# Ones multiplied by TensorE at stage boundaries, channel sums taken in two parts, and another rotation of the x buffers

### What does this kernel compute?

```python
# x: (4, 384, 128, 128) f32
x = x + _L0_conv_ref(_gn(x), ...)   # channel layernorm, 1x1 conv to q, k, v, depthwise 3x3,
                                    # channel attention of 8 heads (softmax of q k^T over pixels),
                                    # out = attn @ v, channel layernorm
x = x + _L1_conv_ref(_gn(x), ...)   # mean and max over pixels -> gate -> a 7x7 kernel per channel:
    x_w = gelu(x_avg @ w_avg.T + b_avg + x_max @ w_max.T + b_max)
    xr = (x_w[:, :, None] * w_mix[None]).reshape(b, c, 7, 7)
    Gx = sqrt(sum(xr * xr, axis=(2, 3))); Nx = Gx / (Gx.mean(axis=1) + EPS)
    kern = gamma * (xr * Nx) + beta  # depthwise 7x7 convolution of the normalised x
# _gn: mean and variance over groups of 12 channels and all pixels
```

### What was edited?

`busy` multiplies ones by ones into a PSUM bank whose content is not read: 25 times before the last part of the first group sums, 9 after the first `stats`, 14 after `rk_ready`, 27 before the second group sums, and 5, 3 and 6 between the small steps after them. The channel sums of the first two of three channel chunks are made before the last third of the blocks has come. In the serial part VectorE's operations are in another order, and the third and fourth diagonal matrices are made apart. `x2` keeps ten places in rotation up to tile 19 and five after it.

```diff
+BUSY_START, BUSY_END = 25, 27
+X_ALL, X_KEPT = X_SLOTS + X_EARLY, X_SLOTS + 1
         def x_slot(T):
-            return T if T < X_SLOTS + X_EARLY else (T - X_EARLY) % X_SLOTS
+            return T % X_ALL if T < 2 * X_ALL else (T - 2 * X_ALL) % X_KEPT
+
+        def freed_for(T):
+            return T + X_ALL if T < X_ALL + X_KEPT else T + X_KEPT if T >= 2 * X_ALL else T2
...
-                    if done < X_SLOTS:
-                        load_x2(done + X_SLOTS + X_EARLY)
-                    elif done >= X_SLOTS + X_EARLY:
-                        load_x2(done + X_SLOTS)
+                    if freed_for(done) < T2:
+                        load_x2(freed_for(done))
                     for v in range(1, NY):
-                        if done == (OUT_Y * v + WIN_Y - PAD - 1) // ROWS_T:
+                        if done == max(2 * X_ALL, (OUT_Y * v + WIN_Y - PAD - 1) // ROWS_T):
...
+            def busy(bank, count):
+                for _ in range(count):
+                    mm(ps[:, bank, 0:P], ones[:], ones[:], start=True, stop=True)
...
-            group_sums(1)
+            pe.wait_ge(par_in, 16 * 7)
+            pe.wait_ge(gst_ready, 1)
+            group_sums(range(G - 1))
+            pe.wait_ge(gn_used, GN_BLOCKS - 2)
+            busy(7, BUSY_START)
+            pe.wait_ge(gst_ready, 2)
+            group_sums([G - 1]).then_inc(gsum_ready, 1)
...
             stats(0, 0)
+            busy(7, 9)
...
             ins.then_inc(rk_ready, 1)
+            busy(5, 14)
...
-            group_sums(2)
+            pe.wait_ge(mean_o_copied, T2)
+            pe.wait_ge(bn_done, T2 - 1)
+            busy(6, BUSY_END)
+            pe.wait_ge(gst_ready, 3)
+            group_sums(range(G)).then_inc(gsum_ready, 1)
+            busy(1, 5)
...
             ins.then_inc(gxm_ready, 1)
-            rows(2)
+            busy(1, 3)
+            rows(2, (2,))
+            rows(3, (3,))
+            busy(1, 6)
...
+            def chunk_sums(lo, hi):
+                dve.wait_ge(gn_used, GN_LOADS * hi)
+                for g in range(lo, hi):
+                    ins = V.bn_aggr(gn_st[:, g, 0, :], gnb[:, g].rearrange("p t s -> p (t s)"))
+                then(ins)
...
+            chunk_sums(0, G - 1)
             moments(range(2 * GN_BLOCKS // 3, GN_BLOCKS))
             dve.wait_ge(par_in, 16 * 7)
-            dve.wait_ge(gn_used, GN_BLOCKS)
-            for g in range(G):
-                ins = V.bn_aggr(gn_st[:, g, 0, :], gnb[:, g].rearrange("p t s -> p (t s)"))
-            then(ins)
+            chunk_sums(G - 1, G)
...
+            then(V.tensor_tensor(const_w, nb2_x, l1s[:, 2].unsqueeze(2), ALU.mult))
...
             dve.wait_ge(mean_row_ready, 1)
+            # w_r and beta_r (three operations) here; they stood after diagonals(2)
             dve.wait_ge(gate_ready, 1)
...
+            then(V.tensor_tensor(sv, l1v[:, 7], mrow[:, 1:2].broadcast_to([P, G, B]), ALU.mult))
+            diagonal(2).then_inc(spread_set, 1)
+            then(V.tensor_tensor(const2, sv, const_w, ALU.mult))
+            then(V.tensor_tensor(const2, const2, const_b, ALU.add))
+            diagonal(3).then_inc(spread_set, 1)
-            diagonals(2).then_inc(spread_set, 1)
```

More of the change, by code:

```diff
@@ L606, in _ @@
             sp.wait_ge(batch_done, 1)
-            for T in range(T2 - X_SLOTS, T2):
+            for T in range(T2 - X_KEPT, T2):
                 sp.wait_ge(x1_stored[x_slot(T)], 16 * LG * x_use(T))
@@ L1056, in _, with group_sums @@
             ins.then_inc(wmean_ready, 1)
-            def group_sums(step):
-                pe.wait_ge(gst_ready, step)
+            def busy(bank, count):
+                for _ in range(count):
+                    mm(ps[:, bank, 0:P], ones[:], ones[:], start=True, stop=True)
+            def group_sums(ks):
                 for m in range(G):
@@ L1063, in group_sums @@
                     for k in near:
[L1064 to L1067, removed]
-            group_sums(1)
+                        if k in ks:
+                            ins = mm(ps[:, 4, 2 * B * m:2 * B * (m + 1)], member[:, k, P * m:P * (m + 1)],
+                                     gn_st[:, k].rearrange("p b s -> p (b s)"), start=(m == 0 and k == near[0]), stop=(k == near[-1]),
+                                     skip_group_check=True)
+                return ins
+            pe.wait_ge(par_in, 16 * 7)
[5 more added lines that the diff above has]
+            group_sums([G - 1]).then_inc(gsum_ready, 1)
             def stats(n, odd):
@@ L1279, in _, with rows @@
                 spread_dev(T)
-            group_sums(2)
+            pe.wait_ge(mean_o_copied, T2)
[4 more added lines that the diff above has]
+            busy(1, 5)
             pe.wait_ge(l1_in, 16 * L1_LOADS)
             pe.wait_ge(batch_done, 1)
-            def rows(v0):
-                pe.wait_ge(spread_set, v0 // 2 + 1)
-                for v in (v0, v0 + 1):
+            def rows(step, vs):
+                pe.wait_ge(spread_set, step)
+                for v in vs:
                     ins = mm(ps[:, 4 + v, 0:CL], ones[:], chan_diag[:, v].rearrange("p g c -> p (g c)")[:, 0:CL], start=True, stop=True)
                 ins.then_inc(rows_ready, 1)
-            rows(0)
+            rows(1, (0, 1))
             pe.wait_ge(pool_ready, 1)
@@ L1389, in _ @@
             V.tensor_copy(bias_u[:], ps[:, 3, 0:M9]).then_inc(wc_ready, 1)
+            def chunk_sums(lo, hi):
[3 more added lines that the diff above has]
+                then(ins)
+                then(V.tensor_tensor(gn_tmp[:, lo:hi, 0], gn_st[:, lo:hi, 0, 0], gn_st[:, lo:hi, 0, 0], ALU.mult))
+                V.tensor_tensor(gn_st[:, lo:hi, 0, 1], gn_st[:, lo:hi, 0, 1], gn_tmp[:, lo:hi, 0], ALU.add).then_inc(gst_ready, 1)
+            chunk_sums(0, G - 1)
             moments(range(2 * GN_BLOCKS // 3, GN_BLOCKS))
             dve.wait_ge(par_in, 16 * 7)
-            dve.wait_ge(gn_used, GN_BLOCKS)
-            for g in range(G):
-                ins = V.bn_aggr(gn_st[:, g, 0, :], gnb[:, g].rearrange("p t s -> p (t s)"))
-            then(ins)
+            chunk_sums(G - 1, G)
             def group_norm(step, r, nb, then):
@@ L1405, in group_norm @@
                 then(V.scalar_tensor_tensor(out=nb, in0=gn_mean[:], scalar=-1.0, in1=r, op0=ALU.mult, op1=ALU.mult))
-            then(V.tensor_tensor(gn_tmp[:, :, 0], gn_st[:, :, 0, 0], gn_st[:, :, 0, 0], ALU.mult))
-            V.tensor_tensor(gn_st[:, :, 0, 1], gn_st[:, :, 0, 1], gn_tmp[:, :, 0], ALU.add).then_inc(gst_ready, 1)
             group_norm(1, gn_r[:], gn_nb[:], then)
@@ L1597, in _ @@
             dve.sem_inc(gst_ready, 1)
-            r2, mean2, sv, const2, nb2, nb2_x = (l1v[:, i] for i in range(8, 14))
+            r2, mean2, sv, const2, nb2, nb2_x, const_w, const_b = (l1v[:, i] for i in range(8, 16))
             group_norm(2, r2, nb2, then)
@@ L1605, in diagonals, with diagonal @@
                                        l1v[:, 8 + v0:10 + v0, 0:LG].broadcast_to(shape), ALU.mult)
+            def diagonal(v):
+                shape = [P, LG, P]
+                return V.tensor_tensor(chan_diag[:, v], ident[:].unsqueeze(1).broadcast_to(shape),
+                                       l1v[:, 8 + v, 0:LG].broadcast_to(shape), ALU.mult)
             diagonals(0).then_inc(spread_set, 1)
@@ L1619, in _ @@
             then(V.tensor_reduce(l1s[:, 2], wmx, AX.X, ALU.add))
+            then(V.tensor_tensor(const_w, nb2_x, l1s[:, 2].unsqueeze(2), ALU.mult))
+            then(V.scalar_tensor_tensor(out=const_b, in0=par["beta"].unsqueeze(2), scalar=float(K7 * K7), in1=nb2_x,
+                                        op0=ALU.mult, op1=ALU.mult))
+            then(V.tensor_tensor(const_b, const_b, ln2_b, ALU.add))
             dve.wait_ge(rows_ready, 1)
@@ L1660, in _ @@
             then(V.tensor_tensor(steps(beta_r), steps(beta_r), delta.unsqueeze(1).broadcast_to([P] + by_step), ALU.add))
+            dve.wait_ge(gate_ready, 1)
+            V.tensor_tensor(l1v[:, 3], ps[:, 3, 0:B * G].rearrange("p (g b) -> p g b", b=B),
+                            l1s[:, 1].unsqueeze(2).broadcast_to([P, G, B]), ALU.add).then_inc(gate_in, 1)
+            dve.wait_ge(gelu_done, 1)
+            dve.wait_ge(wnorm_done, G + 1)
+            gated = l1v[:, 4]
+            then(V.scalar_tensor_tensor(out=l1v[:, 7], in0=gated, scalar=-1.0, in1=gated, op0=ALU.mult, op1=ALU.max))
+            V.tensor_tensor(l1v[:, 6], l1v[:, 7], l1s[:, 0].unsqueeze(2).broadcast_to([P, G, B]), ALU.mult).then_inc(gx_ready, 1)
+            dve.wait_ge(gx_ready, 1)
+            then(V.tensor_tensor(l1v[:, 7], l1v[:, 6], gated, ALU.mult))
+            then(V.tensor_tensor(l1v[:, 7], l1v[:, 7], par["gamma"].unsqueeze(2).broadcast_to([P, G, B]), ALU.mult))
+            dve.wait_ge(gxm_ready, 1)
+            then(V.tensor_scalar(mrow[:, 0], ps[:, 2, 0:B], EPS_NX, None, ALU.add))
+            then(V.reciprocal(mrow[:, 1], mrow[:, 0]))
+            then(V.tensor_tensor(sv, l1v[:, 7], mrow[:, 1:2].broadcast_to([P, G, B]), ALU.mult))
```

(2 more changed lines are left out.)

### Where does the old version spend its time?

The page is one execution under the profiler, slowest core; times in us unless marked ns, Lnnn a source line. Parts: engine busy times, 40 slices in busy tenths (PEclk is TensorE's granted clock), DMA queues, the critical chain, the costliest instruction groups (busy, mean ns, idle before and its releaser), DMA issues.

```text
span 1640.3 us, 28710 instructions; the slowest of 8 cores (1605.1 to 1640.3 us)
## 1 busy us (share of the span) xinstructions
PE 1434.0 (87%) x11025; PEld 715.3 (44%) x11025; DVE 1442.9 (88%) x1483; ACT 1289.1 (79%) x1830; POOL 1193.0 (73%) x643
## 2 busy tenths in 40 slices
PE   0449999999999999999999999999669998847885
PEld 0324444554454545544544545454424443333432
DVE  5855898999999999999999999999839999769984
ACT  0016888999999999999999999999757776616663
POOL 2005987999999999999999999999618877721421
PEclk9658888999999999999999999999779999958987
DMA  9940201202112022022022120200779799956995
GB/s 301 334 138 12 61 27 52 65 27 65 41 51 65 16 67 61 27 65 66 27 65 46 47 64 23 68 15 26 194 234 252 196 257 262 254 139 128 207 192 128
DMA packets 115273, 179.01 MB, mean 109 GB/s; under 512 B 8704, under 2 KB 67456, under 8 KB 111808
## 3 DMA queue, kind: packets, MB, share of 16 engines
q1 hardware_dynamic: 108192, 172.04, 39.0%
q10 hardware_dynamic: 5408, 2.56, 0.8%
q0 software_dynamic: 1536, 2.56, 0.7%
HBM read 126.01 MB, written 51.12 MB: 108 GB/s over the span
## 4 chain that ended last, share of the span: by engine, by line
DVE 39%; PE 30%; DMA 9%; POOL 8%; ACT 7%; issue 4%; SPq 2%; ACTq 1%; POOLq 0%; DVEq 0%
DVE ps L1440 22%; PE ps L1097 18%; POOL arena L680 7%; DMA arena<-in_x 5%; DVE arena L1440 3%; PE ps L1349 3%; DVE arena L1420 3%; PE ps L1109 2%; DMA arena<-v_scratch 2%; PE ps L1119 2%; DVE arena L1566 2%; DVE arena L1562 1%; DVE arena L1550 1%; DMA x_scratch<-arena 1%; ACT arena L801 1%
## 5 line engine op out<-in xcount | busy, mean ns | idle before, releaser
L680 POOL TENSOR_TENSOR arena<-arena 128x1024 f32<-128x1024 f32 (+1 forms) x384 | 902.2, 2353 | 96.7 <-ACT arena L801 67.0
L1440 DVE SCALAR_TENSOR_TENSOR ps<-arena,dw,ps 128x1024 f32<-128x1024 f32 (+1 forms) x672 | 818.5, 1274 | 55.8 <-ACT ps L786 52.1
L1097 PE MATMUL ps<-arena 128*128 128x512 f32 x1728 | 816.1, 616 | 0.3 <-ACT arena L776 0.3
L801 ACT ACTIVATE arena<-arena,dw 128x1024 f32<-128x1024 f32 (+1 forms) x432 | 477.8, 1146 | 14.1 <-POOL arena L680 13.9
L1097 PEld LDWEIGHTS ps<-arena 128*128 128x128 f32 x1728 | 321.9, 195 | 358.3 <-issue 336.6
L776 ACT ACTIVATE arena<-ps,bias_u 128x512 f32<-128x512 f32 x288 | 197.0, 684 | 39.9 <-PE ps L1097 38.4
L1109 PEld LDWEIGHTS ps<-ident,arena 128*128 128x128 f32 x762 | 91.5, 145 | 120.0 <-ACT arena L825 47.4
L447 POOL DMA_DIRECT2D out<-arena x32 | 39.0, 1224 | 144.0 <-ACT arena L1000 143.8
L1349 PE MATMUL ps<-arena 128*26 128x128 f32 (+1 forms) x1536 | 116.5, 462 | 24.9 <-DVE arena L1689 23.6
L717 POOL TENSOR_TENSOR arena<-arena 128x1024 f32<-128x1024 f32 x32 | 76.3, 2385 | 81.5 <-ACT arena L929 48.9
L1109 PE MATMUL ps<-ident,arena 128*128 128x128 f32 x762 | 123.1, 287 | 13.6 <-ACT arena L825 6.2
(11 more groups left out here) (176 smaller groups left out, 1480.0 us busy)
## 6 DMA issues: line engine op xcount, KB each, us to landing
arena<-in_x SPq DMA_DIRECT2D x24, 1024.0 KB, 11.7
arena<-in_x SPq DMA_DIRECT2D x16, 1536.0 KB, 10.5
arena<-in_x SPq DMA_DIRECT2D x32, 768.0 KB, 11.0
v_scratch<-arena SPq DMA_DIRECT2D x45, 512.0 KB, 3.1
arena<-v_scratch SPq DMA_DIRECT2D x32, 576.0 KB, 10.4
arena<-x_scratch SPq DMA_DIRECT2D x95, 192.0 KB, 5.3
x_scratch<-arena SPq DMA_DIRECT2D x32, 256.0 KB, 5.6
arena<-v_scratch SPq DMA_DIRECT2D x32, 192.0 KB, 7.3
```

Of the source, the lines that this page charges most:

```text
L680: nc.gpsimd.tensor_tensor(acc, acc if z > 1 else part(e - 1), part(e), ALU.add).then_inc(pool_step, 1)
L801: A(prod[:, slot, r0 * W:r1 * W].rearrange("p (r w) -> p r w", w=W), ubuf[:, m, r0 + dy:r1 + dy, dx:dx + W], ACT.Copy, scale=dw[:, m, 3 * ...
L1097: ins = mm(ps[:, 4 + t % 2, :], wc[:, k, P * m:P * (m + 1)], xin[:, odd, k, TILE * j:TILE * (j + 1)], start=(k == 0), stop=(k == G - 1))
L1440: V.scalar_tensor_tensor(out=dst if last else acc, in0=ubuf[:, m, r0 + dy:r1 + dy, dx:dx + W], scalar=dw[:, m, 3 * dy + dx:3 * dy + dx + 1 ...
```

### How fast was the old version?

| | |
|---|---|
| profiled execution | 1642.12 us, span 1640.3 us (core 4, the slowest) |
| spans of cores 0 to 3 | 1619.2, 1615.3, 1605.1, 1610.8 us; median clock 0.947 |
| spans of cores 4 to 7 | 1640.3, 1628.2, 1634.5, 1633.0 us; median clock 0.926 |
| busy | PE 87%, DVE 88%, ACT 79%, POOL 73% |
| chain that ended last | DVE 39%, PE 30%, DMA 9%, POOL 8%, ACT 7% |

### What did the forecast say?

It took TensorE's small steps at clock 0.50 to bound the serial parts, and VectorE, later DMA, the 32 tiles. Gains of 3 + 10 + 6 + 4 = 23 us gave 1619 us, range 1602 to 1634.

### Faster or slower?

Faster: a run takes 1.2% less time than it did.

| | before | after |
|---|---|---|
| median time | 1643.82 us (10 runs) | 1626.58 us (11 runs) |
| ratio, with its 95% interval | | 0.9876 [0.9837, 0.9916] |
| profiled execution, us / span | 1642.12 / 1640.3 | 1624.07 / 1622.3 |
| mean span of cores at full clock (cores counted) | 1612.4 us (149) | 1598.9 us (71) |

The kernel is faster by 1.2%, some 20 us. In many executions some cores go through the first 150 us of the convolutions at a granted clock of 0.81 and need 20 us more there. A core without this stretch is called a core at full clock here. It is told by its mean clock: within 0.012 of the usual one of its kernel, 0.947 without the multiplications of ones and 0.958 with them. By those cores the change is worth 1612.4 - 1598.9 = 13.5 us; the 1612.4 is from 25 later executions of the kernel before, that stood beside the first four experiments.

The account below looks back on a forecast made before the run.

Parts of the forecast that it names:

- The x places: Pass over the tiles: loads move from the saturated DMA stretch into the idle one; 4 of VectorE's 14 us lost.
- The early channel sums: Start: nothing by themselves, as they delay the release of input buffers by what they save at the end.
- The last serial part: Before the 7x7 convolution: small TensorE steps halved and a shorter chain; 10 us taken of a sum of 12.
- The shorter order: Last serial part: three 0.56 us operations leave the chain and the diagonal on it is half as large; 2.5 us.
- The attention matrix: Small steps halved: 2.2 us, perhaps 2 more from three shorter steps, less up to 1 for overrun; 3 us.
- The start: Up to the first band: 14 records shrink to four at full clock and the following steps gain too; 6 us.
- The rival of the prediction: Tile pass 15 us longer from loads bunched before v loads, multiplications overrun: 1650 us; no chance of its own given.

Follow-up runs that it names:

- the first four experiments: Kernel after without ones (0.999), with old x places (0.9909), with 10 instead of 5 ones behind the second group sums (0.9885); kernel before plus ones (0.9965).

### Why was the prediction right in the time and wrong in several of its terms?

The prediction gave 1619 us (1602 to 1634) where 1626.58 was measured, and a gain of 23 us. The ratio of 0.9876 makes the gain some 20 us. But in many executions some cores run at a granted clock of 0.81 through the first 150 us of the convolutions and lose 20 us there. Cores without that stretch, told by their mean clock and called cores at full clock below, went from 1612.4 to 1598.9 us, a gain of only 13.5. So the nearness of the predicted time is in part luck: the sum was too large by 9.5 us on a core at full clock.

The main cause of the gain is not one but three, each measured by cores at full clock. The ones multiplied by TensorE gave 4.6 us when they were taken away, and 4.0 when they alone were added to the kernel before. The x places gave 3.7 us when the old ones were put back. The early channel sums and the shorter serial order gave 4.0 us alone. The same kernel differed by 2.7 to 2.8 us between two times at which it ran, so that the three are of equal size is not shown, only that each brings something.

**The last serial part was to give 10 us and gave 5.3 (33.5 to 28.2 us).** This is the largest error: the prediction halved every small TensorE step. Two steps of 3.16 and 7.49 us were to give 5.3 us together, and the others some 4. The 14-record step did halve (3.16 to 1.72). The 36-record step of the gate took 7.49 us on seven of eight cores again, since the granted clock was back at 0.50, the lower of its two levels, before it began. The steps of four and of six records behind the first two took 1.62 and 1.45 us before, and 1.62 and 1.44 after. Taking the ones away alone made the serial part 3.0 us longer, so the clock gave 3.0 us there: 1.4 in the 14 records and some 1.6 in all other steps together.

Why the clock was low again is only known in part. On three cores it fell in the gap of up to 1.24 us in front of the next step. On the other five it fell while TensorE was still multiplying ones, right behind the 14 records, before that gap began. These five had been idle for 0.42 to 0.74 us ahead of the 14 records and the three others for 0.17 us at most; the same division holds on all 40 cores of the five profiled executions with ones. So a part of the cause seems to lie further ahead, at the end of the first ones, but no run tried more of them there. With five more multiplications in the later gap the 36 records began at 1.00 on all eight cores and took 5.2 to 6.1 us, and the serial part took 26.6; but on five of the cores the clock had fallen and come back during the ones, and on all eight it fell again inside the 36 records. What makes it fall inside them stays open.

**The shorter order was to give 2.5 us and gave 2.3, but not for the reason told.** With the ones taken away the serial part took 31.2 us instead of 33.5. The prediction let three VectorE operations of 0.56 us leave the chain of waits. In the profile before they ran from 1475.88 to 1477.62 us beside a TensorE step that ended at 1477.68, so they hardly stood on the chain; moving them away only made sure that the shorter TensorE step counted. What did leave it are six short VectorE operations of 0.19 us each, two of the four records of a TensorE step (1.66 to 1.02 us) and part of the diagonal (0.70 to 0.44 us). The match of 2.5 and 2.3 is luck.

**The attention matrix was to give 3 us and gave some 2.3.** The steps up to the first output matmul gave 1.4. The first step over the output, 24 records, was to give 2.2; its mean over the cores went from 4.14 to 3.28 us, 0.9 less, and this time lies in the pass over the tiles. On four cores it took 2.76 us, on the others 3.34 to 4.70, where the clock had fallen again among the waits and short steps behind the ones. The other cores of the kernel before also took less than the 4.78 us that the prediction read from one core (3.64 to 4.52).

**The start was to give 6 us and gave 3.9.** The way from the last moments to the first convolution matmul is 6.3 us shorter, but the moments end 2.4 us later. That delay belongs to the early channel sums: profiled kernels with them had the last moments at 94.9 us or later, the two without them at 92.8 and 92.9. The prediction had it, and it had the sums bring nothing by themselves, which holds roughly: VectorE's last sums fell from 2.79 to 1.03 us, 1.8 us for a delay of 2.4. TensorE's records there fell from 3.16 us (14 of them) to 0.6 (four), as told. What was sized too high are the steps from there to the first band: they gave some 2 us, where about 3.4 of the 6 were left for them.

**The x places were to give 4 us, and gave some 5 in the pass over the tiles and 3.7 at the end.** The mechanism was as told: a stretch in which DMA ran at 164 to 207 GB/s with the old places runs at 248 to 297 with the new ones, on every core, and VectorE is idle for 20.8 to 25.1 us of the pass instead of 26.3 to 29.4. The single profiled pair had 247.7 and 241.5 us, but the kernel after took 245.9 in another execution, and 0.9 us of the difference belong to the first output step.

**The 7x7 convolution was not in the sum and took 136.6 us, not 132.8.** In the seven other profiled executions it took 132.4 to 135.8 us, with spreads of 8 to 18 us between the cores of one execution, so the 3.8 us are not shown to be given back by the change.

**The rival of the prediction, loads bunched in front of the v loads so that the pass grows by 15 us, didn't come.** In the 90 us after the third stretch of 30 us began, in which DMA now ran at 271 to 274 GB/s, VectorE of core 4 lost 1.0 us in all, and the pass was shorter in every execution with the new places (241.2 to 245.9 us) than in any with the old ones (246.3 to 249.9).

**What the prediction didn't see** is how far the slowest core depends on the clock in the convolutions. A core at 0.81 takes 20 us longer there, more than the whole change is worth on a core. The kernel without ones had a ratio of 0.999, although its cores at full clock were 1612.4 - 1603.5 = 8.9 us faster than those of the kernel before. The gain on cores at full clock was found twice: 13.5 us against executions of the kernel before from another time, and 13.6 when both ran side by side once more. The rest of the 20 us is not shown to be the work of the change.

### What carries over to other kernels?

Work that only keeps TensorE's clock up is worth what the steps behind it then gain, so look in the trace after at the clock at each such step: here it was down again before the longest one, on most cores while the filler still ran. An operation that runs beside a longer one on another engine gives little when it leaves by itself, so read the start of the next step, and not only the operation's own length. Where loads have an idle stretch ahead of a saturated one, more buffers in rotation early on move bytes into it, and the gain can be read from the DMA share of equal stretches. When the metric is the slowest of eight cores and some of them hit a lower clock, compare parts of the program and cores in the same condition before a small change is judged.

### What did the runs show of the hardware?

- A third clock beside 0.50 and 1.00: 0.81 from about 120 to 280 us, with TensorE busy all the time, and then 1.00 again under the same load. It came over cores 4 to 7 in the profiled execution before, over cores 6 and 7 alone after, and over cores 2 and 3 with the early sums and the shorter order alone. The Trainium skill ("TensorE: Matmul & The Clock Gate", in "Seeing it yourself") describes a peak-current limiter that takes the whole die to 13/16 of the clock and holds it while the load lasts. The level agrees (0.81); that it took only a pair of cores of a die in the kernel after and ended after some 150 us under load doesn't, and here the measurement decides.
- The clock can fall while the profile counts TensorE as busy: 36 records of 128x1 in a row, and 1.00 at their start against 0.52 in their second half. It also fell from 1.00 to 0.50 on five of eight cores while 128x128 multiplications of ones ran right behind 14 records of 128x2; those five had been idle for 0.42 to 0.74 us ahead of the 14 records, the others for 0.17 us at most. With five more multiplications it came back to 1.00 where the ones went on.
- A multiplication of ones, 128x128 in f32, is two records. The 25 at the start took 8.58 us on core 6, which began at 0.50 (11 records in 2 us) and ended at 1.00 (24 records in 2.6 us); nine of them at a mean clock of 0.76 took 2.96.
